# Two attention forms in a two-layer transformer: the order of the causal stage, and how plain attention's stacks are stored and loaded

### Which function is being tuned?

```python
x = x + _L0_attn_ref(_layernorm(x), ...)     # plain: softmax(xw . x / sqrt(8)) @ v, then out_w, out_b
x = x + _L0_ffn_ref(_layernorm(x), ...)      # x + causal latent attention, then x + 4 experts
x = x + _L1_attn_ref(_layernorm(x), ...)     # plain, q and k normed to unit length; Wproj, bproj
x = x + _L1_ffn_ref(_layernorm(x), ...)      # 8 experts
```

### What does the change do?

Projection: q's and k's three parts are stored once each (six rows of `qk_dram` in place of twelve), by one DMA per batch in place of five for plain attention; the bias of the output is no longer added there. Attention: a batch's two units are loaded together, in every second step, by twelve q and k DMAs and two for v, which repeat the parts as they fill the stacks; GpSimd adds the bias there. In the causal stage the exps' ring is used in another order, so that a value sum comes two score groups after the exps that it needs, with waits to suit. Plain attention's order in the ring stays.

```diff
@@ -172,10 +172,16 @@
             x_turned = sb("xT", [W, 2, T])
             xT = [x_turned[:, u % 2, :] for u in range(RING)]
         rest = sb("rest", [P, 2, NQ, T])
-        parts = sb("parts", [P, RING, NQ, 3, T], bf16)
+        parts = sb("parts", [P, RING, 3 * NQ, T], bf16)
         if has_v:
             vt = sb("vt", [P, RING, TT, H, VW])
             v_ready, v_taken = sem("v_ready"), sem("v_taken")
+        def part(u, i):
+
+            if keys:
+                return parts[:, u, 2 - i:3 - i, :]
+            return parts[:, u, i:6 - i:5 - 2 * i, :] if NQ == 2 else parts[:, u, i:i + 1, :]
+
         turn = [ps(f"turn{u}", [P, 512]) for u in range(2)]
         weights_in, cleared = sem("weights_in"), sem("cleared")
         normed = sem("normed")
...
@@ -188,11 +194,8 @@
 
 
 
-        Q_COPIES = ((0, 3, 0, True), (3, 2, 1, True))
-        COPIES = (Q_COPIES + ((5, 1, 2, False),) if queries else
-                  ((6, 3, 0, False), (9, 2, 0, False), (11, 1, 0, False)) if keys else
-                  Q_COPIES + ((5, 4, 2, False), (9, 2, 3, False), (11, 1, 3, False)))
-        STORES = len(COPIES) + has_v
+        FIRST_PART = 3 if keys else 0
+        STORES = 1 + has_v
         ordered = sem("ordered")
 
...
@@ -267,13 +270,9 @@
                     sp.dma_start(m.v_dram[bass.ds(b, 1), :, :, :].rearrange("o p t c -> (o p) t c"),
                                  vt[:, u, :, :, :].rearrange("p t h c -> p t (h c)")).then_inc(stored[u], 16)
                 sp.wait_ge(low, b + 1)
-                all_parts = parts[:, u, :, :, :].rearrange("p n k t -> p (n k) t")
-                for row, count, part, repeated in COPIES:
-                    dst = m.qk_dram[bass.ds(b, 1), row:row + count, :, :, :, :]\
-                        .rearrange("o r d x p t -> (o d x p) r t")
-                    some = (all_parts[:, part:part + 1, :].broadcast_to([P, count, T]) if repeated else
-                            all_parts[:, part:part + count, :])
-                    sp.dma_start(dst, some).then_inc(stored[u], 16)
+                dst = m.qk_dram[bass.ds(b, 1), FIRST_PART:FIRST_PART + 3 * NQ, :, :, :, :]\
+                    .rearrange("o r d x p t -> (o d x p) r t")
+                sp.dma_start(dst, parts[:, u, :, :]).then_inc(stored[u], 16)
 
             steps(sp, lambda j, u: run(store, j, u, -LAG))
             for u in range(RING):
...
@@ -293,24 +292,15 @@
                 pool.wait_ge(multiplied, b * 2 + 2)
                 nc.gpsimd.tensor_tensor(qk[:, u, 0, :], a1[:, u % 2, :], a2[:, u % 2, :], ALU.add).then_inc(qk_ready, 1)
 
-            def add_bias(j, u):
-
-                pool.wait_ge(normed, (j * RING + u) * TT + TT)
-                two = m.x[:, bass.ds(j * (RING * TT) + u * TT, TT), :]
-                bias = (m.out_bias if plain else m.proj_bias)[:, :]
-                nc.gpsimd.tensor_tensor(two, two, bias.unsqueeze(1).broadcast_to([P, TT, D]), ALU.add)
-
             def lowest(j, u):
                 b = j * RING + u
                 pool.wait_ge(middle, b + 1)
-                nc.gpsimd.tensor_tensor(parts[:, u, :, 2, :], rest[:, u % 2, :, :], parts[:, u, :, 1, :],
+                nc.gpsimd.tensor_tensor(part(u, 2), rest[:, u % 2, :, :], part(u, 1),
                                         ALU.subtract).then_inc(low, 1)
 
             def step(j, u):
                 if rope:
                     run(rotated, j, u, 0)
-                else:
-                    run(add_bias, j, u, 0)
...
@@ -655,8 +644,10 @@
         t_ready, inverted, t_read = sem("t_ready"), sem("inverted"), sem("t_read")
         ot_ready, ot_out = sem("ot_ready"), sem("ot_out")
         proj_ready, added = sem("proj_ready"), sem("added")
-        masked = sem("masked")
-        STACK_DMAS, MROW_DMAS = 5, 2
+        masked, biased = sem("masked"), sem("biased")
+        bias = None if causal else m.out_bias if m.serial == 1 else m.proj_bias
+        PIECES = ((qst, 0, 0, 3), (qst, 0, 3, 2), (qst, 0, 5, 1), (kst, 3, 0, 3), (kst, 4, 3, 2), (kst, 5, 5, 1))
+        STACK_DMAS, MROW_DMAS = 2 * len(PIECES) + 2, 2
         clears = m.serial == 1
         if clears:
             EMPTY = SLOTS // (UNITS // 4) // P
...
@@ -689,6 +680,9 @@
 
             return k % 2 == 1 and past(j * RING + k - 2)
 
+        EXP_AT = (0, 1, 1, 0) if causal else (0, 0, 1, 1)
+        SUM_AT = (1, 0) if causal else (0, 1)
+
         def max_place(k, p):
 
...
@@ -699,15 +693,16 @@
 
             def load(j, k):
 
-                b, p0 = j * BATCHES + k // 2, UP * (k % 2)
+                b, g = j * BATCHES + k // 2, k // 2
                 for x in range(2):
-                    for st, r0 in ((qst, 0), (kst, 6)):
-                        rows = m.qk_dram[bass.ds(b, 1), r0:r0 + 6, :, x, p0:p0 + UP, :]\
-                            .rearrange("o r d p t -> (o r d) p t")
-                        sp.dma_start(st[HALF * x:HALF * x + ROWS, k, :, :], rows).then_inc(stack_in[k], 16)
-                h0 = (H // 2) * (k % 2)
-                v = m.v_dram[bass.ds(b, 1), :, :, h0 * VW:(h0 + H // 2) * VW].rearrange("o p t c -> (o p) t c")
-                sp.dma_start(vst[:, k, :, :, :].rearrange("p t h c -> p t (h c)"), v).then_inc(stack_in[k], 16)
+                    for st, part, row, count in PIECES:
+                        src = m.qk_dram[bass.ds(b, 1), part:part + count, :, x, :, :].rearrange("o r d p t -> (o r d) (p t)")
+                        r0 = HALF * x + row * HD
+                        sp.dma_start(st[r0:r0 + count * HD, k:k + 2, :, :].rearrange("c k p t -> c (k p t)"), src)                            .then_inc(stack_in[g], 16)
+                for y in range(2):
+                    h0 = (H // 2) * y
+                    v = m.v_dram[bass.ds(b, 1), :, :, h0 * VW:(h0 + H // 2) * VW].rearrange("o p t c -> (o p) t c")
+                    sp.dma_start(vst[:, k + y, :, :, :].rearrange("p t h c -> p t (h c)"), v).then_inc(stack_in[g], 16)
 
             def bring_max(j, k):
...
@@ -726,7 +721,7 @@
                 sp.dma_start(view[bass.ds(n, 1), :, :].rearrange("o p c -> (o p) c"),
                              empty[:, :, :].rearrange("p k d -> p (k d)")).then_inc(emptied, 16)
 
-            for k in range(LEAD):
+            for k in range(0, 6, 2):
                 load(0, k)
             bring_max(0, 0)
...
@@ -734,10 +729,10 @@
                 s = j * RING + k
                 if has_unit(j, k, 1):
                     bring_max(j + (k + 1) // RING, (k + 1) % RING)
-                if has_unit(j, k, LEAD):
-                    if past(s - 2):
-                        sp.wait_ge(pv_done, s * 2 - 4)
-                    load(j + (k + LEAD) // RING, (k + LEAD) % RING)
+                if k % 2 and has_unit(j, k, 5):
+                    if past(s - 1):
+                        sp.wait_ge(pv_done, s * 2 - 2)
+                    load(j + (k + 5) // RING, (k + 5) % RING)
                 if clears and k % 4 == 3:
                     clear_slots(j * (RING // 4) + k // 4)
...
                 i.then_inc(mturned, 1)
+
+            def place_for_scores2(j, k, p):
+
+                u = j * RING + k
+                n = u * UP + p
+                if causal:
+                    if p == 0 and past(u):
+                        pe.wait_ge(exp_done, u * UP)
+                    if p == 1 and past(u):
+                        pe.wait_ge(u_out, u * 2 - 1)
+                        if has_output(j, k):
+                            pe.wait_ge(ot_out, j * BATCHES + (k - 1) // 2)
+                    if p == 2:
+                        pe.wait_ge(exp_done, n)
+                    if p == 3:
+                        if past(u):
+                            pe.wait_ge(u_out, u * 2)
+                        if has_unit(j, k, 1):
+                            pe.wait_ge(mrow_ready, u + 2)
+                else:
+                    if p == 0 and past(u):
+                        pe.wait_ge(u_out, u * 2 - 1)
+                        if has_output(j, k):
+                            pe.wait_ge(ot_out, j * BATCHES + (k - 1) // 2)
+                    if p == 2:
+                        if past(u):
+                            pe.wait_ge(u_out, u * 2)
+                        if has_unit(j, k, 1):
+                            pe.wait_ge(mrow_ready, u + 2)
+                    if p % 2:
+                        pe.wait_ge(exp_done, n)
+
+            def place_for_values(j, k, qd):
+
+                u = j * RING + k
+                if causal and qd == 0:
+                    pe.wait_ge(exp_done, u * UP + 3)
+                elif causal and (not isinstance(j, int) or u + 1 < UNITS):
+                    pe.wait_ge(exp_done, u * UP + UP + 1)
+                elif causal:
+                    pe.wait_ge(exp_done, UNITS * UP)
 
             def scores2(j, k, p):
 
...
@@ -800,20 +836,8 @@
                 n = u * UP + p
                 if p == 0:
                     pe.wait_ge(mrow_in[k], (j + 1) * (MROW_DMAS * 16))
-                    if past(u):
```

(75 more changed lines are left out.)

### What did one profiled run look like?

One profiled execution on the slowest core, in us unless ns is written; L12 is line 12 of the kernel. 1 busy time (PEld: TensorE's weight loads), 2 busy tenths in 40 slices (PEclk: granted clock), 3 DMA queues, 4 the chain that ended last, 5 costly groups with the idle time before them and its releaser, 6 DMA issues. The chain is left out here.

```text
span 2422.3 us, 58271 instructions
## 1 busy us (share of the span) xinstructions
PE 1782.1 (74%) x18220; PEld 1159.1 (48%) x18220; DVE 1604.6 (66%) x3058; ACT 1334.2 (55%) x2447; POOL 792.8 (33%) x1492
## 2 busy tenths in 40 slices
PE   3749989985589688888855099366499998852897
PEld 2424444444467455555534088233244444441786
DVE  6549899987856477777744023599699999753232
ACT  3538888883323366666631044277488888820343
POOL 5510000002423355555536544233100000036354
PEclk9569999998955699999965599777699999955899
DMA  6853333322434322222202367366522222132442
GB/s 186 265 174 113 104 114 101 112 82 79 136 99 142 116 78 75 73 76 72 70 17 77 121 220 238 96 200 198 151 84 81 79 79 79 49 118 77 135 118 56
DMA packets 350458, 274.96 MB, mean 114 GB/s; under 512 B 86707, under 2 KB 299599, under 8 KB 350336
## 3 DMA queue, kind: packets, MB, share of 16 engines
q1 hardware_dynamic: 339008, 248.40, 34.3%
q0 software_dynamic: 11328, 25.04, 3.0%
HBM read 142.03 MB, written 132.47 MB: 113 GB/s over the span
## 5 line engine op out<-in xcount | busy, mean ns | idle before, releaser
L937 DVE TENSOR_REDUCE plain_neg<-plain_max 128x4 f32<-128x1024 f32 x512 | 607.2, 1219 | 87.6 <-PE plain_max L763 85.2
L1046 ACT ACTIVATE plain_prob<-plain_exp 128x1024 f32<-128x1024 f32 x512 | 509.9, 1022 | 49.4 <-PE plain_exp L823 43.1
L937 DVE TENSOR_REDUCE causal_neg<-causal_max 128x6 f32<-128x768 f32 x256 | 238.4, 953 | 85.8 <-PE causal_max L770 84.5
L835 PE MATMUL plain_exp<-plain_prob,plain_vst 128*9 128x256 f32 x4096 | 270.8, 382 | 31.2 <-ACT plain_prob L1046 31.0
L1007 POOL TENSOR_TENSOR plain_msp<-plain_neg,plain_nil 128x16 bf16<-128x16 f32 x128 | 28.2, 220 | 707.5 <-DVE plain_neg L937 707.5
L763 PE MATMUL plain_max<-kept_kst,kept_qst 48*128 48x256 bf16 x2048 | 192.9, 278 | 88.5 <-DVE plain_neg L937 50.5
L1046 ACT ACTIVATE causal_prob<-causal_exp 128x768 f32<-128x768 f32 x256 | 203.6, 810 | 37.1 <-PE causal_exp L823 32.3
L823 PE MATMUL plain_exp<-kept_qst,kept_kst 50*128 50x256 bf16 x2048 | 200.1, 273 | 3.7 <-DMA kept_qst<-plain_mrow 2.4
L1016 POOL TENSOR_SCALAR_AFFINE_SELECT causal_prob<-causal_prob 128x512 f32<-128x512 f32 x256 | 162.4, 634 | 0.0
L835 PE MATMUL causal_exp<-causal_prob,causal_vst 128*9 128x256 f32 (+1 forms) x2048 | 109.2, 331 | 65.7 <-POOL causal_prob L1016 61.6
L835 PEld LDWEIGHTS plain_exp<-plain_prob,plain_vst 128*9 128x9 f32 x4096 | 87.1, 90 | 145.2 <-ACT plain_prob L1046 64.8
(11 more groups left out here) (306 smaller groups left out, 3936.5 us busy)
## 6 DMA issues: line engine op xcount, KB each, us to landing
kept_qst<-qk_stacks SPq DMA_DIRECT2D x384, 96.0 KB, 2.4
kept_kst<-qk_stacks SPq DMA_DIRECT2D x384, 96.0 KB, 2.4
e_wx<-w_experts SPq DMA_DIRECT2D x35, 514.5 KB, 3.8
slots<-plain_empty SPq DMA_DIRECT2D x16, 645.0 KB, 3.3
e_tok<-slots SPq DMA_DIRECT2D x40, 258.0 KB, 2.9
plain_vst<-v_rows SPq DMA_DIRECT2D x128, 72.0 KB, 2.4
e_tok<-places SPq DMA_DIRECT2D x35, 258.0 KB, 2.9
qk_stacks<-plain_parts SPq DMA_DIRECT2D x64, 128.0 KB
```

Source lines behind the costliest of these rows:

```text
L835: i = nc.tensor.matmul(place[32 * g:32 * g + VW, q0:T], vst[:, k, kt, h, :], prob[:, h // 2, h % 2, T * kt:T * kt + T - q0], start=kt == 0 ...
L937: nc.vector.tensor_reduce(neg[:, k % 2, :, :, p].rearrange("p t x -> p x t"), scores, AX.X, ALU.max, negate=True).then_inc(s_read, 1)
L1046: nc.scalar.activation(prob[:, p, :, 0:SW], exp_ring[(0, 0, 1, 1)[p]][:, :, 0:SW], ACT.Exp, scale=SCALE)\
```

### What were the times without the change?

| what | value |
|---|---|
| profiled execution, its time and its span | 2425.17 us, 2422.3 us |
| busy: PE, DVE, ACT, POOL | 1782.1, 1604.6, 1334.2, 792.8 us |
| moved by DMA | 274.96 MB |
| plain stage, 240 to 280 us: PE, DVE, ACT, POOL busy of 40 us | 36.09, 35.93, 33.56, 2.65 us |
| causal stage, 1000 to 1040 us: the same | 32.38, 29.48, 27.02, 21.30 us |
| cosine projection, 1600 to 1640 us: the same | 25.38, 39.13, 29.30, 15.75 us |
| causal stage, two units: from the maxima's issue at 1000.49 us to that at 1013.25 us | 12.76 us |

### What was predicted before the run?

Plain attention was taken as nearly balanced across TensorE, VectorE and ScalarE, the causal stage as waiting for GpSimd's mask, the plain projection for stores. 2428 + 150 + 60 + 10 - 45 = 2603 us, set to 2590 for faster landing; range 2440 to 2650.

### Faster or slower?

Run time went up by 5.4%.

The changed kernel took 2557.98 us (median; 2553.54 to 2558.67) against 2426.95 us before: a ratio of 1.0537, 95% interval 1.0519 to 1.0556. It is 131 us slower.

What follows compares the result with a forecast made beforehand.

Steps and rivals of the forecast that it cites:

- The mechanism that was named: SyncE's queue: one burst of 14 load issues holds it 7.3 us between two units' row maxima, so the second unit waits.
- The terms for the attention stages: Attention: 150 us more in the plain stages, 60 us more in the causal one, some 10 us for the longer first burst.
- the gain in the projections: Projections, with half the bytes stored: 35 us less in the plain one, some 10 us less at the cosine one's end.
- The loop of a pair of units in the plain stages: Plain attention: 14.1 us a pair against 11.74, the second unit's maxima waiting behind the loads; 150 us more in all.
- Its terms: Plain pair's loop: 1.6 us to first load, 7.3 burst, 0.66 to second maxima issue, 2.4 landing, 2.1 to next maxima.
- The longer first burst: Loads at the start: the longer first burst was to add some 10 us.
- The causal stage: Causal attention: the same loop with one more exp, some 14.7 us against 12.76, 60 us more.
- the lagged value sums: Causal stage: value sums two score groups later could give back some 45 us of the 61.6 us mask wait.
- the side where no maxima are late: Rival: issues pass SyncE's queue well under 0.5 us; 45 us gained in causal stage and in projections, 2340 us; faster 0.18.

### Why was the prediction right?

Slower was forecast, 2590 us in a range of 2440 to 2650, and 2558 us was measured. The mechanism that was named is the one that the runs show. The terms for the attention stages were set somewhat too long, 150, 60 and 10 us for a measured 178 in all, and the gain in the projections was set at 45 us and measured at 41; no large errors cancelled.

- **The main cause is the place of the loads in SyncE's queue.** All fourteen loads of a batch are issued in one piece between the row maxima of two units (two small DMAs a unit, without which its second scores cannot start), and the second unit's maxima wait for the last of them: in the changed kernel's trace one unit's are ready at 311.42 us, go out at 315.35, behind the loads, and TensorE stands still for 2.89 us. With the same fourteen issues dealt out seven to a unit, everything else as changed, the kernel took 2377.5 us in place of 2558.0: 180 us hang on the place alone, 119 in the two plain stages and 65 in the causal one by their lengths, less 3 elsewhere. The kernel before with its ten old loads gathered in one burst slowed from 2427.4 to 2470.7 us, so neither a larger number nor the new shape of the pieces is needed for a loss; the burst of ten takes 5.55 us of the queue, that of fourteen 6.87.
- **The loop of a pair of units in the plain stages**, put at 14.1 us against 11.74 before, measured 14.40 us on the mean in the first layer, where a DMA that clears slots goes through the queue at every second burst, and 13.82 in the second; before it was 11.94. Its terms stood up: from one unit's maxima to the first load 1.56 us (305.74 to 307.30; 1.6 set), the burst 6.87 us (307.30 to 314.17; 7.3 set, from 0.52 an issue; the new q and k issues follow each other at some 0.46), from the first to the second DMA of the late maxima 0.77 (0.66 set), from there at 316.12 to the scores that had waited, at 318.12, 2.00 us (2.4 set), and to the next maxima at 320.23 2.11 us (2.1 set). Not set were 1.18 us for the clearing (314.17 to 315.35). The plain stages got 72 and 57 us longer, 129 together against 150 set.
- **The longer first burst**, set at 10 us, is a part of these lengths: from a stage's start to its first second scores it takes 5.2 and 6.0 us more in the plain stages and 5.6 in the causal one, 17 together.
- **The causal stage**, set at 60 us more, took 49 us more; its loop, set at 14.7 us, measured 14.48 on the mean. That the new order lengthens the loop by one exp was borne out too: with the old order put back under the burst the loop measured 13.44 us and the stage 460.9 in place of 484.9. These 1.04 us are more than an exp of 0.81, and the granted clock differed as well (0.90 and 0.97 from 900 to 1160 us); the two were not measured apart.
- **The projections**, set at 45 us less with half of q's and k's bytes stored, gave 30.3 us in the plain and 11.1 us in the cosine one. The bias that left the stage and the smaller number of stores changed with the bytes, and no run separates them.
- **One step failed: that the lagged value sums would give back some 45 us of the 61.6 us spent waiting for the mask.** It entered the forecast only on the side where no maxima are late, so it did not move the number, but it was wrong by half: the new order alone, on the kernel before, took the causal stage from 435.9 to 414.5 us. From 880 to 1160 us TensorE waited 41.2 us for GpSimd's mask before and 37.8 us for ScalarE's exp in that run. The value sums now share a place in the ring with the next unit's first scores, and wait until the exp has read them. The diff says so (`place_for_values` waits for that exp); the sum had not priced it. That the whole missing half hangs on this sharing is read from the trace and not shown by a run without it.
- **Not in the forecast: TensorE's clock.** It was granted in full all through the plain stage before (1.00 from 240 to 520 us) and at 0.92 on the mean over the same stretch after. That is inside the measured 129 us, and what it adds was not measured apart.

The Trainium skill, in "DMA: Bandwidth & Descriptors", section "Anatomy of one DMA — SWDGE (gpsimd) path", says that DMA engines do not wait on semaphores: the issuing sequencer waits, before dispatch. This trace agrees as far as SyncE's queue shows it: after the late maxima it issues nothing until 320.23 us, 0.02 us after the next ones are ready, and the next fourteen loads come behind these. The same section, written for DMAs that GpSimd issues, puts a DMA's fixed cost at about 2.0 us; the 2.00 us from the maxima's second issue by SyncE to the scores that use them stand beside that.

### What carries over to other kernels?

Gathering transfers into fewer, larger rounds is not free on an in-order issue queue: count the queue's time between two small transfers on which the compute waits (here fourteen issues, 0.46 us each for q and k and 0.8 for v, 6.87 us together, where the kernel before had 4.28 us from a unit's first load at 306.79 to the next maxima at 311.07), and deal the bulk out in portions that fit the gap. A reordering that takes one wait away should be read for the buffer it now shares: the wait for the mask came back, at nine tenths of its length, as a wait for the buffer's reader. The same reorder gained 21 us alone and lost 24 us under the burst, so an edit is to be judged with the queue that it will run beside.

### What did the runs show of the hardware?

The time that an issue takes in SyncE's queue does not go by the bytes that it moves. In the changed kernel three pieces of 96, 64 and 32 KB take 1.12 to 1.27 us together, and the store of 384 KB 0.38 us, as long as one of the five stores (0.38 us at the median) that it replaced; a 4 KB copy of maxima takes 0.62 us at the median, a load of 72 KB of v 0.61.

After a stand of 2.89 us TensorE's clock fell. In the timeline of the plain pair the wait ends at 318.12; the scores then and the value sums at 318.45 still take 0.40 and 1.05 us as before the wait, but from 319.5 on first scores take 0.64 us where 0.39 is usual (320.31), and the value sums at 321.95 1.56 us. The granted clock (the third number from the end) of the stretches says the same:

```profile
318.10:319.50 1.40, 1.38 (x22) 0.66 (x22) 0.00 (x0) 0.85 (x1) 0.00 (x0) 1.00 0.00 0
319.50:323.40 3.90, 3.86 (x39) 1.56 (x36) 3.27 (x3) 2.65 (x5) 0.00 (x0) 0.56 0.13 41
323.40:328.00 4.60, 4.60 (x62) 2.84 (x58) 3.57 (x7) 3.88 (x6) 1.08 (x3) 1.00 0.45 138
```

The levels are 2.4 and 1.2 GHz; a full stretch of the plain stage shows 1.00 of the higher before the change and with the burst dealt out, and 0.92 with the burst. The Trainium skill's "TensorE: Matmul & The Clock Gate", section "HAM oscillation — how this bites in real kernels", describes this pattern, waits for DMA between bursts of products after which the next ones start at the low clock. The trace agrees in part: after the stand of 2.71 us which ended at 374.57 the first scores already took 0.61 us, while after that of 2.89 us the first products still took their usual time, as told above.
